# Decays moved off the rope tables, x centred ahead of the transposes, in a new order of the work

**Profiler page.** The page is one execution under the profiler, slowest core; times in us unless marked ns, Lnnn a source line. Parts: engine busy times, 40 slices in busy tenths (PEclk is TensorE's granted clock), DMA queues, the critical chain, the costliest instruction groups (busy, mean ns, idle before and its releaser), DMA issues.

```text
span 106.9 us, 3221 instructions; the slowest of 8 cores (106.2 to 106.9 us)
## 1 busy us (share of the span) xinstructions
PE 101.8 (95%) x1268; PEld 81.7 (76%) x1268; DVE 79.5 (74%) x257; ACT 66.7 (62%) x168; POOL 43.5 (41%) x94
## 2 busy tenths in 40 slices
PE   5996999999996999999999999999999999999996
PEld 4643767797884768677776778888888899999994
DVE  5599987779787899999999989562224276689481
ACT  5640848779688377856784688979794557123210
POOL 6987047328221072242396014384993142100300
DMA  2999100000000000000000000000000000001001
GB/s 29 259 291 316 81 6 0 3 6 0 9 0 0 0 0 5 6 2 2 5 0 8 0 8 2 0 6 8 0 0 0 0 6 0 0 0 55 0 0 49
DMA packets 1534, 3.10 MB, mean 29 GB/s; under 512 B 176, under 2 KB 1264, under 8 KB 1392
## 3 DMA queue, kind: packets, MB, share of 16 engines
q1 hardware_dynamic: 1376, 2.71, 9.0%
q10 hardware_dynamic: 144, 0.20, 0.6%
HBM read 2.61 MB, written 0.26 MB: 27 GB/s over the span
## 4 chain that ended last, share of the span: by engine, by line
PE 83%; DVE 10%; ACT 3%; issue 2%; DVEq 0%
PE bank L684 16%; PE bank L420 11%; PE bank L648 9%; PE bank L413 7%; PE bank L722 7%; PE bank L691 6%; PE bank L558 6%; PE bank L583 5%; PE bank L476 4%; PE bank L506 3%; DVE mneg L1032 3%; PE bank L546 2%; DVE qk L1019 1%; DVE heads_s L1001 1%; PE bank L529 1%
## 5 line engine op out<-in xcount | busy, mean ns | idle before, releaser
L1032 DVE TENSOR_REDUCE mneg<-bank 128x1 f32<-128x384 f32 (+3 forms) x48 | 25.5, 593 | 1.8 <-PE bank L558 1.7
L838 ACT ACTIVATE p<-bank 128x512 f32<-128x512 f32 (+1 forms) x48 | 21.3, 537 | 4.3 <-PE bank L583 4.2
L1172 POOL TENSOR_SCALAR_AFFINE_SELECT p<-p 128x256 f32<-128x256 f32 x32 | 12.7, 418 | 19.9 <-ACT p L838 19.2
L864 ACT ACTIVATE p<-bank 128x256 f32<-128x256 f32 (+2 forms) x21 | 8.7, 434 | 14.3 <-PE bank L684 14.1
L722 PE MATMUL bank<-zeros 128*128 128x256 bf16 x78 | 12.2, 303 | 1.1 <-DVE zeros L1142 1.1
L558 PE MATMUL bank<-k_s,q_s 32*128 32x128 f32 (+3 forms) x64 | 11.3, 389 | 0.1
L722 PEld LDWEIGHTS bank<-zeros 128*128 128x128 bf16 x78 | 8.0, 108 | 3.9 <-DVE zeros L1142 1.1
L648 PE MATMUL bank<-p,v2x 128*32 128x128 f32 x320 | 10.6, 275 | 0.0
L583 PE MATMUL bank<-q_s,k_s 32*128 32x128 f32 x160 | 10.6, 280 | 0.0
L684 PE MATMUL bank<-p,sb_experts 128*128 128x128 f32 (+1 forms) x60 | 10.3, 313 | 0.0
L684 PE MATMUL bank<-xfT,sb_experts 128*128 128x128 f32 (+1 forms) x54 | 9.8, 315 | 0.0
(11 more groups left out here) (166 smaller groups left out, 205.5 us busy)
## 6 DMA issues: line engine op xcount, KB each, us to landing
sb_experts<-experts_dram SPq DMA_DIRECT2D x1, 1600.0 KB, 9.8
sb_third<-third_dram SPq DMA_DIRECT2D x1, 258.0 KB, 4.8
sb_second<-second_dram SPq DMA_DIRECT2D x1, 194.0 KB, 4.2
sb_first<-first_dram ACTq DMA_DIRECT2D x1, 192.0 KB, 3.9
lead<-x_dram SPq DMA_DIRECT2D x1, 176.0 KB, 3.7
lead<-x_dram SPq DMA_DIRECT2D x1, 128.0 KB, 3.7
q_s<-mT SPq DMA_DIRECT2D x8, 4.0 KB
out_dram<-lead SPq DMA_DIRECT2D x1, 128.0 KB, 1.8
```

Of the source, the lines that this page charges most:

```text
L838: A_(p2[t, x, kp][:, j].rearrange("p a k n -> p (a k n)"), src[:, 0:256 * len(keys(t, kp))], ACT.Exp, scale=float(D) ** -0.5).then_inc(S[" ...
L864: A_(hidden[c][dst][:, 0:blocks, :].rearrange("p m n -> p (m n)"), src[:, 0:128 * len(chunk(c)) * blocks], func, **affine)\
L1032: V.tensor_reduce(out, scores, AX.X, ALU.max, negate=True).then_inc(S["max_read"], 1)
L1172: Q.affine_select(out=diag, in_=diag, compare_op=ALU.is_ge, fill=0.0, base=0, pattern=[[0, 2], [1, 128]], channel_multiplier=-1).then_inc( ...
```

**Old kernel.**

| what | before |
|---|---|
| time, median of 3 (lowest to highest) | 108.85 us (108.8 to 110.48) |
| the profiled execution's own time | 108.76 us |
| its span on the slowest core | 106.9 us |
| TensorE busy | 101.8 us (95%) |
| VectorE busy | 79.5 us (74%) |
| ScalarE busy | 66.7 us (62%) |
| GpSimd busy | 43.5 us (41%) |

**Task.**

```python
x = x + retention(layernorm(x)); x = x + ffn(layernorm(x))
# retention
q, k, v = proj(Wq), proj(Wk), proj(Wv); q, k = rope(q), rope(k)
qk = einsum('bhtd,bhsd->bhts', q, k) / sqrt(D) * decay       # gamma_h ** (n - m), causal
out = groupnorm_per_head(einsum('bhts,bhsd->bhtd', qk, v)) * gn_weight + gn_bias
return out @ Wo.T
# ffn
h = rms(x, n1_w); q, k = rms(heads(wq), qn_w), rms(heads(wk), kn_w); v = heads(wv)
x = x + causal_softmax_attention(q, k, v) @ wo.T             # first 32 channels unchanged
xf = rms(x, n2_w); wts = normalised_top2(softmax(xf @ gate_w.T))
o0 = gelu(xf @ e0_up.T) @ e0_down.T
o1 = silu(xf @ e1_w1.T) * (xf @ e1_w2.T) @ e1_down.T
o2 = gelu(gelu(gelu(xf @ e2_l1.T) @ e2_l2.T) @ e2_l3.T) @ e2_l4.T
o3 = gelu(gelu(xf @ e3_down.T) @ e3_up.T) @ e3_out.T
return x + sum(wts[:, e] * o[e] for e in range(4))           # first 32 channels unchanged
```

**Modification.** Keys and queries are rotated with plain cosine and sine, broadcast over the heads from the loaded tables. The decay of the keys' tokens goes to the values (V1, now on VectorE, one operation with the scale of the norm). The decay of the queries' tokens and the factor of 1/sqrt(D) are left out, and the epsilon of the group norm is scaled in their place, as the norm cancels the rest. x is centred on VectorE before it is transposed, so W1 is gone; the statistics come in three groups. The root of the group norm (ScalarE) now reads what VectorE made of the sums, and the residual on GpSimd (BS) is a step of its own. The table of steps has a new order throughout.

```diff
-LEAD = ((0, 2), (2, 2))
+LEAD = ((0, 1), (1, 1), (2, 2))
...
@@ -67,23 +67,23 @@
 
 
 TABLE = """
-WM 4 14, MK, WM 4 1, CV, WM 4 6, LN 0, LN 1, WM 4 10, XT 0, W1, XT 1, Q1 0, TB 0, TB 1, RP 0, TB 2, Q1 1, Q1 2, QT 0, V1 0, KT 0
-W2, RP 1, TB 3, RP 2, V1 1, ST 0, KT 1, QT 1, SC 0 0 + SC 0 1, Q1 3, RP 3, SC 1 0 + SC 1 1, RO 0, WM 4 5, V1 2, CM, QT 2, N1 0
-GV 0, GR 0, GN 0, RO 1, KT 2, ST 1, N1 1, GV 1, ON 0, ST 2, KT 3, GR 1, WO1 0, V1 3, CS, X1 0, WT 0, GN 1, SC 2 0 + SC 2 1
-SC 3 0 + SC 3 1, Q2 0, HV 0, HR 0, WM 4 12, ON 1, WQ 0, RM 0, RO 2, RO 3, WO1 1, HI 1 0, WT 1, HI 0 0, X1 1, LO 1 0, N1 2, Q2 1
-LO 0 0, GV 2, GR 2, HV 1, WQ 1, WM 4 15, GN 2, S2 0 0, S2 1 0, HR 1, RM 1, WM 4 11, ON 2, MX 0 1 0, WT 2, WO1 2, X1 2, HI 1 1
-MX 0 1 1, HI 0 1, Z 0, LO 1 1, Q2 2, MX 0 0 1, Q2 3, MT 0 1, S2 1 1, WM 4 8, WQ 2, LO 0 1, SH 0 1, HV 2, HR 2, MX 0 0 0, S2 0 1
-RM 2, HI 1 2, WM 14 0, MX 1 0 0, HI 0 2, LO 1 2, EX 0 1 0 1, LO 0 2, EX 0 1 0 0, WM 4 9, MX 1 0 1, MT 0 0, MX 1 1 0, SH 0 0
-S2 0 2, S2 1 2, MX 1 1 1, MT 1 0, S2 1 3, S2 0 3, MX 2 0 0 1, EX 0 0 0 0, MX 3 0 1 0, WM 4 13, MT 1 1, SH 1 0
-MX 3 1 0 1 + EX 1 0 0 1, EX 1 0 0 0, MX 3 0 0 0, WM 4 4, MX 3 0 0 1, Z 1, SH 1 1, EX 1 1 0 1, MX 3 0 1 1 + EX 1 1 0 0, PV 1 0 0
-MX 3 1 1 0, EX 0 0 0 1, MT 3 0, MX 3 1 1 1, PV 1 1 0, MX 2 0 0 0, OT 1, MX 3 1 0 0, SH 3 0, EX 3 0 0 1, MX 2 0 1 0 + EX 3 0 0 0
-PV 0 0 0, PV 0 1 0, OT 0, MT 3 1, MX 2 0 1 1 + EX 3 0 1 0, MX 2 1 0 1 + EX 3 0 1 1, N2 0, WM 4 16, MT 2 0, MX 2 1 1 0, SH 3 1
-EX 3 1 0 0, EX 3 1 0 1, N2 1, MX 2 1 1 1, SH 2 0, EX 3 1 1 0, PV 3 0 0, AO 0, MX 2 1 0 0 + EX 3 1 1 1, EX 2 0 1 0, PV 3 1 0
-WO2 0, Y 0, T2 0, MT 2 1, EX 2 0 0 0 + EX 2 0 0 1, PV 3 0 1, PV 3 1 1, OT 3, T3 0, EX 2 0 1 1, Z 2, SH 2 1
-EX 2 1 1 0 + EX 2 1 1 1, PV 2 0 0, XF 0, N2 3, PV 2 0 1, EX 2 1 0 1 + EX 2 1 0 0, GT 0, U 0, AO 1, L1 0, PV 2 1 0, PV 2 1 1
-U0 0, OT 2, GX 0, WO2 1, Y 1, T2 1, N2 2, L2 0, D3 0, T3 1, AO 2, G 0, WO2 2, XF 1, Y 2, T2 2, T3 2, L3 0, G 1, XF 2, U0 1, U3 0
-H1 0, GT 1, L1 1, L1 2, GX 1, G 2, RT 0, D3 1, DA 0, DA 1, U3 1, D3 2, RT 1, DB 0, L2 1, U 1, H1 1, U 2, H1 2, GT 2, L2 2, GX 2
-RT 2, OUT 0, U0 2, DA 3, U3 2, L3 1, DA 2, L3 2, DB 1, DB 2, WM 4 7, OUT 1, WM 4 2, OUT 2, WM 4 3
+WM 4 13, MK, LN 0, LN 1, WM 4 10, WM 4 7, LN 2, WM 4 2, WM 4 6, XT 0, XT 1, Q1 0, XT 2, Q1 1, RP 0, V1 0, RP 1, Q1 2, KT 0, QT 0
+ST 0, Q1 3, V1 1, QT 1, CS, KT 1, RP 2, SC 0 0 + SC 0 1, SC 1 0, SC 1 1, RO 0, W2, N1 0, RP 3, GV 0, GR 0, GN 0, CV, CM, RO 1
+KT 2, V1 2, QT 2, ST 1, N1 1, GV 1, V1 3, ON 0, KT 3, ST 2, WO1 0, WT 0, X1 0, GR 1, GN 1, SC 2 0 + SC 2 1, SC 3 0 + SC 3 1
+ON 1, Q2 0, HV 0, WQ 0, HR 0, RO 2, RO 3, RM 0, WO1 1, Z 0, HI 1 0, X1 1, WT 1, LO 1 0, HI 0 0, N1 2, GV 2, LO 0 0, Q2 1, HV 1
+GR 2, WQ 1, S2 1 0, WM 4 5, GN 2, HR 1, S2 0 0, WM 4 3, ON 2, RM 1, HI 1 1, MX 0 0 1 + MX 0 1 0, WO1 2, X1 2, HI 0 1, WT 2
+LO 0 1, MX 0 1 1 + MX 0 0 0, Q2 2, Q2 3, HV 2, S2 0 1, MT 0 1, SH 0 1, WM 14 0, HR 2, LO 1 1, S2 1 1, WM 4 11, WQ 2, RM 2
+MX 1 0 0 + EX 0 1 0 1, HI 1 2, HI 0 2, LO 1 2, MX 1 1 1, WM 4 9, LO 0 2, MX 1 1 0, S2 1 2, EX 0 1 0 0, MX 1 0 1, Z 1, S2 0 2
+WM 4 12, MT 1 1, MT 0 0, MX 2 0 1 0, S2 1 3, MX 2 0 0 0, SH 0 0, MT 1 0, SH 1 0, WM 4 15, MX 2 0 1 1, EX 0 0 0 0 + EX 0 0 0 1
+MX 2 0 0 1, S2 0 3, MX 2 1 0 0 + EX 1 0 0 1, MX 2 1 1 1, MT 2 0, WM 4 14, MX 2 1 1 0 + EX 1 0 0 0, SH 2 0, MX 3 0 0 1, PV 0 0 0
+PV 0 1 0, OT 0, EX 2 0 1 0 + EX 2 0 1 1, MX 2 1 0 1, WM 4 4, MX 3 0 0 0, SH 1 1, EX 1 1 0 1, WM 4 8, MT 2 1, N2 0, SH 2 1
+MX 3 0 1 1, EX 2 0 0 1 + EX 1 1 0 0, MX 3 1 1 0, PV 1 0 0, MX 3 0 1 0 + EX 2 0 0 0, MX 3 1 0 0, PV 1 1 0, OT 1, MT 3 0, SH 3 0
+EX 2 1 1 0, MX 3 1 1 1, EX 2 1 0 0 + EX 2 1 0 1, WM 4 16, N2 1, MX 3 1 0 1, EX 3 0 0 1, PV 2 0 0, AO 0, MT 3 1, EX 2 1 1 1
+EX 3 0 1 0, WO2 0, EX 3 0 1 1 + EX 3 0 0 0, SH 3 1, Y 0, T2 0, BS 0, PV 2 1 0, EX 3 1 0 0 + EX 3 1 0 1, PV 2 0 1, PV 2 1 1
+EX 3 1 1 0, EX 3 1 1 1, PV 3 0 0, T3 0, PV 3 1 0, OT 2, Z 2, N2 2, PV 3 0 1, AO 2, XF 0, PV 3 1 1, D3 0, L1 0, OT 3, N2 3, U 0
+AO 1, G 0, WO2 1, WO2 2, Y 1, T2 1, Y 2, U3 0, T2 2, L2 0, T3 1, T3 2, XF 1, XF 2, U0 0, GT 0, D3 1, D3 2, GT 2, L1 2, GT 1
+GX 2, L1 1, U3 2, H1 0, GX 0, G 1, L2 2, GX 1, RT 1, U 1, BS 1, G 2, L3 0, U0 2, U 2, H1 1, BS 2, L2 1, RT 0, RT 2, U0 1, H1 2
+U3 1, L3 1, DA 3, DA 0, DA 2, DA 1, DB 0, L3 2, DB 1, OUT 0, DB 2, WM 4 1, OUT 1, OUT 2
 """
...
-        "decay": np.concatenate([dq, dk], 1).astype(f), "cos": by_token(cos), "sin": by_token(sin),
+        "decay": np.concatenate([dk, EPS_LN * D * dk * dk], 1).astype(f), "cos": by_token(cos), "sin": by_token(sin),
...
             def xt(h):
...
-                await_(x_loaded[h], 16)
-                transposed(("XT", h), [x_in[:, t, :] for t in chunk(h, LEAD)])
+                await_(S["x_centred"], NTH["LN", h])
+                transposed(("XT", h), [z[:, t, :] for t in chunk(h, LEAD)])
 
             def q1(t):
-                await_(w1_ready, 1)
+                await_(loaded["first"], 16)
...
             def group_root(h):
-                act.wait_ge(S["group_sum"], h + 1)
+                act.wait_ge(S["group_var"], h + 1)
+                at = part(MID, h)
+                A_(flat(group_l[:, at]), flat(group_v[:, at]), ACT.Ln).then_inc(S["group_log"], 1)
...
             def ln(h):
-                dve.wait_ge(x_loaded[h], 16)
+                dve.wait_ge(x_loaded[LEAD[h][0] // PT], 16)
                 moments(x_in, 0, chunk(h, LEAD))
+                for t in chunk(h, LEAD):
+                    last = V.tensor_scalar(z[:, t, :], x_in[:, t, :], mv[:, 0, t, 0:1], None, ALU.subtract)
+                last.then_inc(S["x_centred"], 1)
...
             def rotate(t):
...
+                factor = lambda name: w[name][:, D * t:D * t + D].unsqueeze(1).broadcast_to([128, 2 * H, D])
                 for k in range(2):
-                    V.scalar_tensor_tensor(parts(sq[:, t, :], k), parts(src[:, 0:2 * C], 1 - k), r, parts(turn[:, t, 1, :], k), ALU.mult, ALU.mult)
-                V.scalar_tensor_tensor(raw[:, t, :], src[:, 0:2 * C], r, turn[:, t, 0, :], ALU.mult, ALU.mult).then_inc(S["rope_read"], 1)
+                    V.scalar_tensor_tensor(whole(sq[:, t, :])[:, :, side(k)], whole(src[:, 0:2 * C])[:, :, side(1 - k)], r, factor("sin")[:, :, side(k)],
+                                           ALU.mult, ALU.mult)
+                V.scalar_tensor_tensor(whole(raw[:, t, :]), whole(src[:, 0:2 * C]), r, factor("cos"), ALU.mult, ALU.mult).then_inc(S["rope_read"], 1)
...
+            def first_values(t):
+
+                dve.wait_ge(S["rope_read"], NTH["RP", t])
+                if t == 0:
+                    dve.wait_ge(v1_cleared, 1)
+                V.scalar_tensor_tensor(values(v1x, t, SHIFT), heads(source(("Q1", t))[:, 2 * C:3 * C].unsqueeze(1)), lead_y[:, t:t + 1],
+                                       bc(w["decay"][:, 0:H], D), ALU.mult, ALU.mult).then_inc(S["v1_ready"], 1)
...
-                V.tensor_scalar(group_v[:, at], group_s[:, at], 1.0 / D, EPS_LN, ALU.mult, ALU.add).then_inc(S["group_var"], 1)
+                V.scalar_tensor_tensor(group_v[:, at], group_s[:, at], 1.0 / D, w["decay"][:, H:2 * H].unsqueeze(1).broadcast_to([128, MID[h][1], H]),
+                                       ALU.mult, ALU.add).then_inc(S["group_var"], 1)
```

More of the change, by code:

```diff
@@ L123, in units_of @@
     return [step] if name in FILLS else []
-FILLS = ("W1", "W2", "XT", "Q1", "QT", "KT", "ST", "RO", "N1", "ON", "WO1", "WT", "Q2", "S2", "MT", "N2", "AO", "WO2", "XF", "GT", "G", "U",
+FILLS = ("W2", "XT", "Q1", "QT", "KT", "ST", "RO", "N1", "ON", "WO1", "WT", "Q2", "S2", "MT", "N2", "AO", "WO2", "XF", "GT", "G", "U",
          "L1", "D3", "L2", "U3", "L3", "U0", "DA", "DB")
@@ L149, in ordinals @@
         if step not in nth and step[0] not in ("SC", "MX", "EX"):
-            kind = (step[1] // PT,) if step[0] in ("OT", "TB") else ()
+            kind = (step[1] // PT,) if step[0] == "OT" else ()
             count(step, (step[0], *kind))
@@ L191, in tables @@
     loc = np.arange(128)
-    dq = gam[None, :] ** loc[:, None] / np.sqrt(D)
     dk = gam[None, :] ** (-loc[:, None].astype(np.float64))
@@ L234, in build @@
         tri = sb("tri", [128, 128])
-        turn = sb("turn", [128, NT, 2, 2 * C])
         mean = sb("mean", [128, 2, C])
@@ L313, in build @@
         ident_cleared, ident_made, masks_filled, masks_made = (sem(n) for n in ("ident_cleared", "ident_made", "masks_filled", "masks_made"))
-        (eps_set, keys_cleared, stacks_cleared, ones_set, v1_cleared, v2_cleared, v2_ones, consts_made, mean_made, scaled_made, w1_ready, w2_ready) = (
+        (eps_set, keys_cleared, stacks_cleared, ones_set, v1_cleared, v2_cleared, v2_ones, consts_made, mean_made, scaled_made, w2_ready) = (
             sem(n) for n in ("eps_set", "keys_cleared", "stacks_cleared", "ones_set", "v1_cleared", "v2_cleared", "v2_ones", "consts_made", "mean_made",
-                             "scaled_made", "w1_ready", "w2_ready"))
+                             "scaled_made", "w2_ready"))
         scored = sem("scored")
```

(59 more changed lines are left out.)

**After the run.** The kernel now needs 3.4% more time.

The changed kernel takes 112.6 us (median of 4 runs, 112.59 to 112.85) against 109.03 us before: 1.0341 times as long, with an interval of 1.0309 to 1.0372; the ratio is of fast runs alone and leaves out one slow run of 110.48 us of the kernel before. The profiled execution took 112.59 us.

A forecast was written before the change was run, and what follows sets the result against it. VectorE was taken to bound the front (8.57 of 9.20 us busy from 4.6 to 13.8 us), TensorE the last third. 108.85 - 0.6 - 0.5 - 0.3 = 107.4 us, range 105.2 to 109.7 us.

The forecast's parts named there:

- the scaling and the rotation of tile 3 now stand behind the first masks, which saves time there: Front, from the first masks to the first normalisation: moving this work behind the masks was to save 0.5 us more.
- the first rotation starts near 7.6 us instead of 8.22: Front, VectorE: 1.86 us of rope tables go, about 0.8 us of centring x and 0.4 us of statistics come.
- 1.1 us ahead at the first normalisation (0.6 at the first masks and 0.5 behind them): Front: 0.6 us saved up to the first masks and 0.5 us more up to the first normalisation.
- the middle keeps its length, and the order gains 0.3 us: From 50 to 64 us, VectorE 95% busy with total work about unchanged; the order there counted as 0.3 us gained.
- moving the first values to VectorE costs about 0.29 us each: Front: the first values move to VectorE at about 0.29 us each, two of them ahead of the first masks.
- The way to the other side that was named: End: routers and combines pile up, 3 us of VectorE work uncovered, 110.5 us; slower by over 2% had chance 0.10.

**Why the prediction was wrong.**

**The main cause.** The prediction gave 107.4 us and at most 109.7; measured were 112.6, 3.4% above the kernel before. One instruction explains it. The new order puts the scaling of the second mean matrix on VectorE (a tensor_scalar, 128x128, SBUF to SBUF, 0.31 us before) at the moment when GpSimd ends a 0.64 us select and begins a 1.86 us memset of v2x. On six of eight cores it took 2.54 us and ended with the memset, and TensorE waited 2.1 us for it, with the product of that matrix as its next work. On two of these six the granted clock then fell to a mean of 0.58 and 0.59 from 17.9 to 22 us, that is to the lower of its two levels (1.2 in place of 2.4 GHz) for most of the stretch. From the end of the scaling to the first residual core 7 took 6.87 us and core 5, at full clock, 5.47, so the fall cost 1.4 us. The slowest core sets the time, and in each of the four executions it was one with the lower clock: seven of the 32 core spans had a mean clock of 0.984 or 0.985, and they are the seven of 110.2 us or more. With the same scaling written as a tensor_tensor product, and nothing moved, it took 0.28 us on all cores and the kernel 109.26 us: 3.3 of the 3.6 us are gone. With the tensor_scalar kept and the memset moved back to the front, the scaling took 0.74 us and the kernel 109.73 us.

The Trainium skill, "SBUF — State Buffer", section "Who interferes with whom", says that tensor_scalar can enter a mode that needs the port pair which VectorE shares with GpSimd, and that the loser of the pair blocks for the whole instruction. The trace agrees: 2.54 us beside a memset of 1.86, and usual durations (0.60 and 0.29 us) for scalar_tensor_tensor and tensor_tensor there. The section also says that whoever issues first gets the pair. The traces differ: the scaling was under way 0.6 us ahead of the memset on all eight cores, and on six of them the memset went first.

**Step: the scaling and the rotation of tile 3 now stand behind the first masks, which saves time there.** This is the step that failed. It was priced as a gain of 0.5 us up to the first normalisation; there the changed kernel was 1.25 us late (21.23 us against 19.98, medians over the eight cores). The masks did begin 0.8 us earlier, but the prediction read only how long the instruction had taken in its old place and not what GpSimd would do beside it in the new one: it had no term for a wait between the two engines. The diff showed both moves: the scaling to after the first retained output, the memset from the load's wait to after the first group norm. And the trace of the kernel before held a small case of the same thing:

```profile
18.80 0.62 DVE L975 TENSOR_SCALAR group_v<-group_s 128x16 f32<-128x16 f32 x1
...
18.88 0.52 POOL L1229 MEMSET stack_k<- 128x512 f32 x1
...
21.50 0.17 DVE L975 TENSOR_SCALAR group_v<-group_s 128x16 f32<-128x16 f32 x1
```

The tensor_scalar of the first group variance took 0.62 to 0.64 us on all eight cores and ended with a memset that began 0.08 us after it; with no memset beside it the same instruction took 0.17.

**Step: the first rotation starts near 7.6 us instead of 8.22.** Right. It started at 6.72 to 7.45 us in the changed kernel, against 7.49 to 8.22 before, by core. The subtracts and the third group of statistics were priced at 1.2 us together; on core 0 VectorE took 2.92 us from the first statistics to the rotation, where it took 1.76 to the rope tables before, so they added 1.16. The subtracts alone took more than priced (0.29, 0.29 and 0.48 us for two, against 0.8), the third group less. The price of 1.49 us for the removed product of the weights held for three of the eight cores; the others took 0.81 to 1.11 us for it.

**Step: 1.1 us ahead at the first normalisation (0.6 at the first masks and 0.5 behind them).** The sum came out once the stall was gone, in part by luck: with the scaling as a tensor_tensor product the first normalisation started at 18.82 us against 19.98 (medians over the eight cores), 1.16 us earlier. But 1.03 us of it were there at the first masks, and 0.88 when the sums of the first group were taken; the step behind that was 0.45 us shorter because the group variance is no longer a tensor_scalar held by a memset (0.17 us in place of 0.62), which the prediction did not count.

**Step: the middle keeps its length, and the order gains 0.3 us.** Wrong by its sign. With the scaling as a product the lead of 1.16 us was gone at the end (median span of the cores 106.65 us against 106.45), and the time was no better than before (109.26 against 108.95): 1.4 us were given back. Part of it went to the zero products: the new order has 42 in place of 34 from 38 to 66 us on core 0, 5.86 us of TensorE against 4.73. With eight of them taken out the kernel took 108.76 us, 0.5 us less. The rest, some 0.9 us, is lost behind the first normalisation; no run here singles out where, and it stays open. TensorE's own account says how the lead could vanish: by the medians over the cores it was busy 101.0 us in both kernels and idle 5.3 us before and 5.7 with the product, so VectorE's lead took neither work nor waiting from the engine that was full. The prediction took VectorE's lead for time saved, though its own row of the front had TensorE busy 8.09 of 9.20 us.

**Step: moving the first values to VectorE costs about 0.29 us each.** The duration was near (0.34 to 0.35 us), but the price left out who waits. When the new operations ran in the order of before, the values of tile 1 stood behind the rotation of tile 2 on VectorE and held a bank, and TensorE waited 0.9 to 1.2 us for them on six cores. In that order the kernel took 109.34 us, and 108.79 us with four more zero products at the front, which is the time of the kernel before: the new operations alone bring nothing. In the new order the trace shows no such wait.

**The way to the other side that was named**, routers and combines that pile up at the end, did not occur. On the two cores without the stall the last product, zero products left aside, ended at 104.4 and 104.5 us, before at 103.8 to 104.6, and TensorE idled under 0.1 us from 66 to 104 us.

**What to carry to other kernels.**

When an order moves a tensor_scalar on VectorE, look at what GpSimd runs at the new place; a long memset there can hold it for the memset's whole length (2.54 us beside one of 1.86). A tensor_scalar that takes several times its usual time somewhere in the trace you already have is the sign to look for. Put long clears into a wait that exists anyway, or write the operation in a form that runs beside them, and ask first whether TensorE has other work until it is done. An engine that starts earlier saves only what the full engine loses in work or in waits: count that engine's busy time, idle time and filler work before and after.

**What was not expected of the hardware.**

- A waiting VectorE instruction was overtaken. The tensor_scalar started 0.03 to 0.04 us ahead of the select by the records, and on six of eight cores the memset that followed the select still went first. On two cores, with the same distances to 0.03 us, it did not. In the kernel before, the tensor_scalar of 0.62 us was overtaken by a memset that began 0.08 us after it, on all eight cores. What decides is open.
- Form decides who waits. The tensor_scalar beside the select took 0.74 us (select 0.64). The tensor_tensor product took 0.28, and the select beside it 0.75.
- The first projection of the same size took 1.54 us on one core and 0.85 on another while the profile gave a granted clock of 1.00 for both. What came ahead: 16 zero products (3.60 us) and 0.4 to 1.1 us of idleness on the seven cores that took 1.53 us or more, but 0.4 on the one with 0.85 too. With 20 zero products it was 0.82 to 0.88 us on seven of eight cores. The durations told of it, the clock column did not, and what decides is open.
- The same wait of 2.1 us was followed by a lower granted clock on two cores and not on four others in the same execution. Without that wait (the scaling as a product) no core of ten executions showed it.
